# Four edge passes of a graph network: which gathered columns are copied row by row from SyncE, in how many passes, and how wide a copied row is

## The chip, the core and the metric

The kernel runs on one core of a Trainium2 chip. A core has five engines with queues of their own: TensorE (PE), VectorE (DVE), ScalarE (ACT), GpSimd (POOL) and SyncE (SP). SyncE computes nothing; it waits, loads numbers into its registers and issues DMAs. All DMAs, from SyncE and from GpSimd, run on the same 16 DMA engines. The metric is device microseconds of one execution; a smaller time is better.

## The reference, cut to what matters

Four layers of a graph network run on 6250 nodes with 128 numbers each and 206250 edges (src, dst). Every layer normalizes the nodes, computes something for every edge from the rows of its two nodes, and sums by node:

```python
# layer 0: softmax over the edges of a source, sum over the edges of a destination
scores = jnp.sum(query * key, axis=2)
e = jnp.exp(scores - segment_max(scores, src)[src])
alpha = e / segment_sum(e, src)[src] * cnt[src]
out = segment_sum(msg * alpha, dst)
# layer 1: edge softmax by destination (8 heads); layer 2: the same (4 heads), scores from two numbers a head
probs = e / denom[targets]
agg = segment_sum(probs * v[sources], targets)
# layer 3
agg = segment_sum(edge_weight[:, None] * x[row], col)
```

## The kernel before, in words

The kernel first sorts the edges by source and carries a payload along, and then walks all edges in five passes: pB by source, and pA, p1, p2 and p3 by destination (one for each layer). The edges, padded to 206336, lie in 128 partitions with T = 1612 columns each. A pass goes over the columns in **halves** of K = 13 columns; two halves (b = 0 and 1) make a **pair**, and a pass has 62 pairs, so 124 halves and 1612 columns.

What a half needs from the other node of each edge is **gathered**: `pass_pool` (L1413) issues for each column one indirect DMA, which brings 128 rows of a table in DRAM into the buffer of that half, 128x264 numbers in pA (table qm), 128x256 in p1 (kv), 128x132 in p2 (h), 128x128 in p3 (x). There are two buffers, one for each b. GpSimd waits for `free{b}` before it fills a buffer again; VectorE gives it after the last use of the buffer's rows, at L1503 to L1505, or in p1 at L1501.

What a half needs of its own destinations, the **near rows** (`region<-start_rows_by_dst`, in p2 `region<-start_ed`), is one plain DMA that SyncE issues (`near_load`, L1715) a pair ahead. ScalarE copies them (L1602), and VectorE spreads them by a scan (L1484). VectorE then does the products (L1514, L1569, L1577), a reduction (L1518), and the scan that sums along the sorted edges (L1584). ScalarE copies that scan's last column for the next half (L1677), lays out the result (L1678), and SyncE stores it (`pass_store`, L1706).

In two passes, p1 and p3, GpSimd does not gather every column. In every fourth pair the last column of half b = 1 is left out of its gathers (25 instead of 26 in that pair), and SyncE brings it. Its row numbers are known early: VectorE, TensorE and ScalarE put them into `numbers_i` before pass pA, one partition for a column. SyncE then does three things:

- at the top of a pair it loads its share of a column's 128 row numbers into registers (L1742, a TENSOR_LOAD: 32 numbers in each of four pairs),
- in each half it issues a plain DMA for each of 16 of these rows (`row_ahead`, L1738), from the table in DRAM to `rows_ahead`, also in DRAM, with a register as the row's address,
- when the 128 rows are there and the buffer is free, one DMA takes the column from `rows_ahead` into the buffer (`column_in_sp`, L1751).

The class `Ahead(pairs, at)` holds the spacing: `OFTEN = Ahead(4, 0)` has 15 columns in a pass, `SELDOM = Ahead(5, 15)` has 12 (its row numbers are computed in the kernel before too, but no pass uses them). SyncE's queue is in order; in a pair of p1 it reads: row numbers, then for each b the near rows of the next pair (wait on `made`), the column (if there is one and b is 0), 16 row copies, the bias load (L1710), the store (wait on `laid`).

Of the kernel before, what the change touches and what calls it, by code (L numbers as in the profile page):

```python
# [95 lines left out]
def graph_layers_kernel(nc, A, out):  # L96
    with ExitStack() as ctx:
# [5 lines left out]
        def S(name):  # L103
            if name not in sems:
                sems[name] = ctx.enter_context(nc.semaphore(name))
            return sems[name]
# [11 lines left out]
        def dram(name, shape, dt=F32):  # L118
            return nc.dram_tensor(name, shape, dt).ap()
# [199 lines left out]
        paya_dram = dram("payload_by_dst", [EP, PW])  # L319
        q0_t = dram("q0", [NN * P, D])  # L320
        k0_t = dram("k0", [NN * P, D])
        qm0_t = dram("qm0", [NN * P, 264])
        q1_t = dram("q1", [NN * P, D])
        kv1_t = dram("kv1", [NN * P, 2 * D])
        h2_t = dram("h2", [NN * P, D + 4])
        ed2_t = dram("ed2", [NN * P, 4])
        x3_t = dram("x3", [NN * P, D])
        ahead_t = dram("rows_ahead", [OFTEN.cols, P, 264])
        keyrow_t = [dram(f"keyrow{o}", [P, T], I16) for o in range(2)]

        qxb_t = dram("start_rows_by_src", [EP + NPAD, D])
# [55 lines left out]
        P2 = Pass("p2", H2, 32, True, h2_t, ed2_t, edx_t, 136)  # L387
        P3 = Pass("p3", 1, D, False, x3_t, None, None, D)
        passes = [PB, PA, P1, P2, P3]
        AHEAD = {P1: OFTEN, P3: OFTEN}  # L390
        for q in passes:
            q.ahead = AHEAD[q] if q in AHEAD else None
        for q in passes:
# [125 lines left out]
        def loads_sp(sp):  # L519
            n = [0]  # L520

            def load(dst, src):
                n[0] += 1
                sp.dma_start(dst, src).then_inc(S("loaded"), 16)

            def row(name):
                return A[name].rearrange("(a d) -> a d", a=1)

            sp.wait_ge(S("padded"), 4)
            full, rest = E // C, E % C  # L530
            with nc.allow_non_contiguous_dma(reason="the edge after each partition's run"):
                sp.dma_start(next_i[0:full - 1, :], A["dst"][0:full * C].rearrange("(p c) -> p c", c=C)[1:full, 0:1]).then_inc(S("ends_in"), 16)
                sp.dma_start(next_i[full - 1:full, :], A["dst"][full * C:full * C + 1].rearrange("(p c) -> p c", p=1)).then_inc(S("ends_in"), 16)
            for name, dst in (("src", X), ("dst", Y)):
                d = dst.bitcast(I32)
                sp.dma_start(d[0:full, :], A[name][0:full * C].rearrange("(p c) -> p c", c=C)).then_inc(S("ends_in"), 16)
                sp.dma_start(d[full:full + 1, 0:rest], A[name][full * C:E].rearrange("(p c) -> p c", p=1)).then_inc(S("ends_in"), 16)
            whole = N // P
            sp.dma_start(xsb[:, 0:whole, :], A["x"][0:whole * P, :].rearrange("(j p) w -> p j w", p=P)).then_inc(S("x_in"), 16)
            sp.dma_start(xsb[0:N - whole * P, whole, :], A["x"][whole * P:N, :]).then_inc(S("x_in"), 16)  # L540
            for j, nm in enumerate("kqm"):
                load(wcat0[:, j * D:(j + 1) * D], A["L0_gnn_W" + nm])
                load(bcat0[:, j * D:(j + 1) * D], row("L0_gnn_b" + nm).to_broadcast([P, D]))
            for j, nm in enumerate("qkv"):
                load(wcat1[:, j * D:(j + 1) * D], A["L1_gnn_W" + nm])
                load(bcat1[:, j * D:(j + 1) * D], row("L1_gnn_b" + nm).to_broadcast([P, D]))
            load(w1_0[:, :], A["L0_gnn_W1"])
            load(w2_0[:, :], A["L0_gnn_W2"])
            load(b2_0[:, :], row("L0_gnn_b2").to_broadcast([P, D]))
            with nc.allow_non_contiguous_dma(reason="a column of 128 values"):  # L550
                for j, nm in enumerate(("b1", "gamma", "beta")):
                    load(bncol[:, j:j + 1], A["L0_gnn_" + nm].rearrange("(p a) -> p a", a=1))
            sp.wait_ge(S("dummies"), DUMMIES)
            for j in range(2):
                load(we_wide[j * EF:(j + 1) * EF, WE_AT + j * 8:WE_AT + (j + 1) * 8], A["L1_gnn_We"])
            with nc.allow_non_contiguous_dma(reason="a column of 8 values, repeated"):
                load(be_col[:, :], A["L1_gnn_be"].rearrange("(a h) -> a h", a=1).to_broadcast([P // 8, 8]).unsqueeze(2))
            load(wo_1[:, :], A["L1_gnn_Wo"])
            load(bo_1[:, :], row("L1_gnn_bo").to_broadcast([P, D]))
            load(w_2[:, 0:D].rearrange("i (h o) -> i h o", h=H2), A["L2_gnn_W"].rearrange("h i o -> i h o"))  # L560
            for j, nm in enumerate(("src", "dst")):
                load(avec[:, j, :], A["L2_gnn_a_" + nm].rearrange("(a h) o b -> a (h o b)", a=1).to_broadcast([P, D]))
                load(w3raw[:, j, :], A[f"L3_gnn_W{j + 1}"])
                load(b3[:, j, :], row(f"L3_gnn_b{j + 1}").to_broadcast([P, D]))
            assert n[0] == NLOADS, n[0]

            for q in passes:
                sp.dma_start(q.ps[EP:EP + 1, :], ctz[:, 0:q.W]).then_inc(S("dummy_rows"), 16)
            edges_in(sp, (("dst", seg_i), ("src", oth_i[1])), S("edges_in"))

        NLOADS = 6 + 6 + 3 + 3 + 3 + 2 + 1 + 6
        NDUMMY = 5

# [432 lines left out]
        def edges_in(sp, what, sem):  # L1008

            full, rest = E // T, E % T  # L1010
            for name, dst in what:
                for a, z in ((0, full // 16 * 16), (full // 16 * 16, full)):
                    sp.dma_start(dst[a:z, 0:T], A[name][a * T:z * T].rearrange("(p t) -> p t", t=T)).then_inc(sem, 16)
                sp.dma_start(dst[full:full + 1, 0:rest], A[name][full * T:E].rearrange("(p t) -> p t", p=1)).then_inc(sem, 16)
# [719 lines left out]

        def row_ahead(sp, q, j, r, number):

            wd = q.tabs.shape[1]
            sp.dma_start(ahead_t[j, r:r + 1, 0:wd], q.tabs[bass.ds(number, 1), :]).then_inc(S(f"row_ahead{column_number(q, j) % 2}"), 16)  # L1738

        def numbers_of(q, j, a, z):  # L1740

# [16 lines left out]
        def pass_sp(sp, q):  # L1758
            for b in range(2):
                sp.sem_inc(q.s(f"sent{b}"), 16)  # L1760
            if q.near is not None:
                for nm in q.started:
                    sp.wait_ge(S(nm[0]), nm[1])
            for b in range(2):
                if q.near is not None:
                    near_load(sp, q, 0, b)
                if q is P1:
                    bias_load(sp, 0, b)

            if q.ahead:  # L1770
                sp.wait_ge(S("numbers"), 4)
                for nm in q.needs:
                    sp.wait_ge(S(nm[0]), nm[1])

            def two(i, last):
                if q is PB:
                    zeros_chunk_sp(sp, i)
                j = i // q.ahead.pairs if q.ahead else 0
                fetch = q.ahead and j < q.ahead.cols
                if fetch:  # L1780
                    a, z = part_of(q, i)
                    numbers = numbers_of(q, j, a, z)
                for b in range(2):
                    if not last and q.near is not None:
                        sp.wait_ge(*q.on("made", i * 6 + (3 * b + 1)))
                        near_load(sp, q, i + 1, b)
                    if brought(q, i, 1) and not b:
                        column_in_sp(sp, q, columns_ahead(q, i) - 1)
                    if fetch:
                        mid = (a + z) // 2  # L1790
                        for r in (range(a, mid), range(mid, z))[b]:
                            row_ahead(sp, q, j, r, numbers[r - a])
                    if not last and q is P1:
                        sp.wait_ge(S(f"bias_used{b}"), i + 1)
                        bias_load(sp, i + 1, b)
                    if q is PB and not b and i + 2 < NPAY:
                        payload_in(sp, i + 2)
                    if q is PB and b and i:
                        payload_out(sp, i - 1)
                    pass_store(sp, q, i, b)  # L1800
                if q is PB and last:
                    payload_out(sp, i)

            if q is PB:
                payload_in(sp, 0)
                payload_in(sp, 1)
            peeled = 2 if q is PB else 1
            for i in range(IT // 2 - peeled):
                two(i, False)
            for i in range(IT // 2 - peeled, IT // 2):  # L1810
                two(i, i == IT // 2 - 1)
# [586 lines left out]
```

## Time and profile before

| | |
|---|---|
| median of 3 runs | 11399.87 us (11397.88 to 11400.9) |
| the profiled execution | 11405.53 us |
| its span, first to last instruction | 11403.5 us |
| GpSimd busy | 72% of the span |
| VectorE / ScalarE busy | 63% / 47% |
| passes pB, pA, p1, p2, p3, first to last gather | 2011, 2014, 2025, 2011, 1992 us |

The five passes hold nearly nine tenths of the span; the rest is the sort, the tables and the ends of the layers. The last row of the table is the difference of two instruction starts, from the view of the gathers' line.

### The profile page before, as it was taken

To read this page: it belongs to the slowest core of one execution; us is meant where nothing else is said; L and a number is where in the kernel's file an instruction comes from. 1 tells how busy PE (TensorE), PEld (TensorE's weight loads), DVE (VectorE), ACT (ScalarE), POOL (GpSimd) and SP (SyncE) were. 2 spreads that over 40 slices of the span, in tenths; PEclk is the share of its full clock that TensorE was granted. 3 is DMA by queue.
4 is the path that set the end of the run, shared out by engine and by line. 5 is a ranking of instruction groups with operands and counts; after the bars stand their busy time and mean duration, and the time that the engine had idled before them with its cause. 6 is when DMAs were issued, how large, how long until landed. Compare 5 with 4: busy or idle time off the path is not lost.

```text
span 11403.5 us, 49869 instructions
## 1 busy us (share of the span) xinstructions
PE 958.1 (8%) x3313; PEld 677.5 (6%) x3313; DVE 7213.4 (63%) x6973; ACT 5406.0 (47%) x6327; POOL 8162.0 (72%) x8602
## 2 busy tenths in 40 slices
PE   4122222221000000030000001100000000000001
PEld 3111111110000000010000000000000000000001
DVE  8745555553888888859999997444545443333334
ACT  6244444442666666546666665333333333333332
POOL 2177777777777777667777776777777767777776
PEclk8555555555555555565555555555555555555555
DMA  8756666663666666646666665333333333333333
GB/s 306 274 195 202 204 204 200 205 200 112 212 214 213 213 214 211 200 145 222 223 221 224 221 225 173 89 113 113 110 113 110 113 96 105 108 108 106 106 108 98
DMA packets 918124, 1946.97 MB, mean 171 GB/s; under 512 B 336914, under 2 KB 552682, under 8 KB 917369
## 3 DMA queue, kind: packets, MB, share of 16 engines
q1 hardware_dynamic: 586976, 1132.18, 28.5%
q0 software_dynamic: 330704, 811.70, 25.1%
q14 instruction: 272, 2.22, 0.1%
q8 instruction: 28, 0.46, 0.0%
q10 hardware_dynamic: 144, 0.41, 0.0%
HBM read 1204.65 MB, written 741.68 MB: 171 GB/s over the span
## 4 chain that ended last, share of the span: by engine, by line
POOL 50%; issue 21%; DVE 14%; ACT 7%; DMA 5%; SPq 1%; PE 1%; POOLq 0%; DVEq 0%; ACTq 0%
POOL region L1413 47%; DVE work L1584 4%; ACT work L1678 3%; DVE psB L1484 3%; DMA region<-x,ix_s 2%; DVE psR L1569 2%; DVE psR L1577 2%; DMA region<-start_rows_by_dst 2%; POOL work L1920 1%; ACT psB L1615 1%; DVE region L686 1%; DVE region L687 1%; SPq L1742 1%; POOL start_rows_by_dst L1166 0%; POOL start_ed L1002 0%
## 5 line engine op out<-in xcount | busy, mean ns | idle before, releaser
L1584 DVE TENSOR_TENSOR_SCAN work<-work,psR 128x1792 f32<-128x1792 f32 (+2 forms) x496 | 1971.4, 3975 | 90.2 <-DVE ix_s L1503 54.6
L1413 POOL DMA_INDIRECT region<-kv,ix_s x1597 | 1511.0, 946 | 515.7 <-issue 481.5
L1413 POOL DMA_INDIRECT region<-qm,ix_s x1612 | 1524.1, 945 | 492.8 <-issue 490.5
L1413 POOL DMA_INDIRECT region<-k,ix_s x1612 | 1521.1, 944 | 491.3 <-issue 491.0
L1413 POOL DMA_INDIRECT region<-h,ix_s x1612 | 1520.9, 943 | 491.3 <-issue 489.1
L1413 POOL DMA_INDIRECT region<-x,ix_s x1597 | 1506.7, 943 | 498.0 <-issue 452.6
L1602 ACT COPY work<-region 128x1664 f32<-128x1664 f32 (+1 forms) x496 | 1162.4, 2344 | 1380.3 <-DMA region<-start_rows_by_dst 834.0
L1484 DVE TENSOR_TENSOR_SCAN psB<-psB,work 128x1792 f32<-128x1792 f32 (+1 forms) x496 | 1485.2, 2994 | 416.9 <-ACT psB L1615 379.8
L1678 ACT COPY work<-work 128x1664 f32<-128x1664 f32 (+2 forms) x496 | 1538.9, 3103 | 0.0
L1677 ACT COPY psR<-work 128x128 f32<-128x128 f32 (+2 forms) x496 | 189.5, 382 | 2439.0 <-DVEq L1585 2167.7
L1514 DVE TENSOR_TENSOR work<-region,psB 128x1664 f32<-128x1664 f32 x372 | 702.3, 1888 | 800.2 <-DMA region<-k,ix_s 527.8
L1569 DVE TENSOR_TENSOR psR<-region,psB 128x1664 f32<-128x1664 f32 x124 | 235.1, 1896 | 1230.7 <-DMA region<-x,ix_s 1230.7
L1615 ACT ACTIVATE psB<-restart 128x1792 f32<-128x1792 bf16 (+1 forms) x496 | 647.4, 1305 | 15.6
L1577 DVE TENSOR_TENSOR psR<-region,psR 128x1664 f32<-128x1664 f32 x248 | 467.0, 1883 | 212.5 <-ACT work L1656 212.5
L1532 DVE TENSOR_TENSOR s_max<-region,psB 128x52 f32<-128x52 f32 x124 | 30.4, 245 | 740.4 <-DMA region<-h,ix_s 740.4
L1518 DVE TENSOR_REDUCE psR<-work 128x52 f32<-128x1664 f32 (+1 forms) x248 | 469.9, 1895 | 8.7 <-DVE work L1514 0.2
L1656 ACT ACTIVATE work<-dd 128x56 f32<-128x56 f32 (+2 forms) x372 | 463.0, 1245 | 0.0
L1619 ACT ACTIVATE work<-restart 128x1792 f32<-128x1792 bf16 x248 | 417.7, 1684 | 0.0
L1311 PE MATMUL psR<-work,we_wide 128*128 128x384 f32 x620 | 326.2, 702 | 871.1 <-ACT work L1333 871.1
L1885 PE MATMUL psB<-work,ones 128*128 128x512 f32 x6 | 5.9, 1114 | 4069.4 <-DVEq L1821 4069.4
L1882 PE MATMUL psR<-cst,contT 128*128 128x128 f32 x4 | 1.6, 502 | 4120.1 <-DVEq L1843 4120.1
L1613 ACT COPY work<-psB 128x128 f32<-128x128 f32 (+1 forms) x492 | 156.9, 319 | 383.5 <-DVE s_max L1532 318.4
(343 smaller groups left out, 5054.3 us busy)
## 6 DMA issues: line engine op xcount, KB each, us to landing
region<-start_rows_by_dst SPq DMA_DIRECT2D x248, 832.0 KB
state_p<-work SPq DMA_DIRECT2D x124, 936.0 KB, 4.1
state_p<-work SPq DMA_DIRECT2D x124, 884.0 KB, 3.9
region<-start_rows_by_src SPq DMA_DIRECT2D x124, 832.0 KB
start_rows_by_dst<-zero_t SPq DMA_DIRECT2D x62, 1664.0 KB, 7.6
state_pA<-work SPq DMA_DIRECT2D x124, 832.0 KB, 4.9
state_p<-work SPq DMA_DIRECT2D x124, 832.0 KB, 3.5
start_rows_by_src<-zero_t SPq DMA_DIRECT2D x1, 59904.0 KB, 163.6
```

What stands on the lines that cost most here:

```text
L1413: g_.indirect_dma_start(to[b][:, k, 0:wd_s], None, q.tabs, bass.IndirectOffsetOnAxis(ap=ix_s[b][:, k:k + 1], axis=0))\
L1484: nc.vector.tensor_tensor_scan(near_ps[:, 0:m], near_ps[:, 0:m], q.zt[:, 0:m], 0.0, ALU.mult, ALU.add).then_inc(q.s("held"), 1)
L1514: nc.vector.tensor_tensor(q.prod, rs[:, :, 0:D], hv[:, :, 1:K + 1].rearrange("p f t -> p t f"), ALU.mult).then_inc(q.s("dotted"), 1)
L1518: c.did(nc.vector.tensor_reduce(s.rearrange("p h t -> p t h"), q.prod.rearrange("p t (h d) -> p t h d", h=H), AX.X, ALU.add))
L1569: c.did(nc.vector.tensor_tensor(bvv[:, :, 1:K + 1].rearrange("p f t -> p t f"), rs[:, :, 0:D], w.unsqueeze(2).to_broadcast([P, K, D]), ALU ...
L1577: c.did(nc.vector.tensor_tensor(bvh[:, :, 0:dh, 1:K + 1].rearrange("p h j t -> p t h j"), rs[:, :, off:off + D].rearrange("p t (h j) -> p ...
L1584: c.do(nc.vector.tensor_tensor_scan(q.st[:, 0:F * (K + 1)], decay_at(q, b)[:, 0:F * (K + 1)], summed[:, 0:F * (K + 1)], 0.0, ALU.mult, ALU ...
L1602: nc.scalar.copy(f_by_t(q.zt, q.HF)[:, :, 1:K + 1].rearrange("p f t -> p t f"), rows_d[b][:, :, :].rearrange("p t w -> p (t w)")[:, 0:K * ...
L1615: nc.scalar.activation(f_by_t(near_ps, q.HF), restart[q.o][:, bass.ds(n, 1), :].to_broadcast([P, q.HF, K + 1]), ACT.Exp).then_inc(q.s("mad ...
L1619: return nc.scalar.activation(f_by_t(decay_at(q, b), q.F), restart[q.o][:, bass.ds(n, 1), :].to_broadcast([P, q.F, K + 1]), ACT.Exp)
L1656: nc.scalar.activation(f_by_t(decay_at(q, b), F).rearrange("p (h j) t -> p h j t", h=H), heads(dd, q).unsqueeze(2).to_broadcast([P, H, dh ...
L1678: ins = nc.scalar.copy(pr[:, :, 0:F], stv[:, :, 1:K + 1].rearrange("p f t -> p t f"))
```

## The change

The change does three things. All four passes by destination use the spacing SELDOM, so every fifth pair (every tenth half) has 25 gathers instead of 26, and SyncE copies 12 columns in each of pA, p1, p2 and p3. A copied row is longer than the row of the table: 269, 257, 137 and 131 numbers in place of 264, 256, 132 and 128, and the source is taken from the table as one flat run, so the copy ends in the first numbers of the next row. Those counts are prime. The tables get one row more, which SyncE fills with zeros at the start in six small DMAs, and `rows_ahead` rows are 288 numbers wide. Only the table's own width is taken on into the buffer.

```diff
-        qm0_t = dram("qm0", [NN * P, 264])
+        qm0_t = dram("qm0", [NN * P + 1, 264])
...
-        ahead_t = dram("rows_ahead", [OFTEN.cols, P, 264])
+        ahead_t = dram("rows_ahead", [OFTEN.cols, P, 288])
...
-        AHEAD = {P1: OFTEN, P3: OFTEN}
+        AHEAD = {PA: SELDOM, P1: SELDOM, P2: SELDOM, P3: SELDOM}
+        COPIED = {PA: 269, P1: 257, P2: 137, P3: 131}
...
+            for t in (qm0_t, kv1_t, h2_t, x3_t):
+                w = t.shape[1]
+                for c in range(0, w, 144):
+                    n = min(144, w - c)
+                    sp.dma_start(t[NN * P:NN * P + 1, c:c + n], ctz[:, 0:n]).then_inc(S("dummy_rows"), 16)
...
-        NDUMMY = 5
+        NDUMMY = 5 + 6
...
         def row_ahead(sp, q, j, r, number):
-            wd = q.tabs.shape[1]
-            sp.dma_start(ahead_t[j, r:r + 1, 0:wd], q.tabs[bass.ds(number, 1), :]).then_inc(S(f"row_ahead{column_number(q, j) % 2}"), 16)
+            d, wd = q.tabs.shape[1], COPIED[q]
+            row = q.tabs.rearrange("n d -> (n d)")[bass.ds(number * d, wd)].rearrange("(a d) -> a d", a=1)
+            sp.dma_start(ahead_t[j, r:r + 1, 0:wd], row).then_inc(S(f"row_ahead{column_number(q, j) % 2}"), 16)
...
             if q.ahead:
                 sp.wait_ge(S("numbers"), 4)
+                sp.wait_ge(S("dummy_rows"), 16 * NDUMMY)
```

The changed lines move the later ones down: L1413 becomes L1419, L1706 L1712, L1715 L1721, L1738 L1745, L1742 L1749.

On GpSimd's queue, the loop over pass pA reads before (each pair the same, 26 gathers, over 62 turns):

```order
L1424 ISA
L1413 DMA region<-qm,ix_s 128x264 x26
L1424 REGISTER_ALU
L1424 COMPARE_AND_BRANCH
```

and after the change, two pairs stand ahead of a loop of 12 turns, and a turn has five pairs:

```order
L1419 DMA region<-qm,ix_s 128x264 x52
L1426 UNCONDITIONAL_BRANCH
L1426 ISA
L1419 DMA region<-qm,ix_s 128x264 x26
L1414 REGISTER_ALU
L1419 DMA region<-qm,ix_s 128x264 x26
L1414 REGISTER_ALU
L1419 DMA region<-qm,ix_s 128x264 x26
L1414 REGISTER_ALU
L1419 DMA region<-qm,ix_s 128x264 x26
L1414 REGISTER_ALU
L1419 DMA region<-qm,ix_s 128x264 x25
```

Of five pairs one has 25 gathers now; p2 changes in the same way, and p1 and p3 go from one in four to one in five.

On SyncE's queue, a pair of pass pA held only near rows and stores before:

```order
L1706 DMA state_pA<-work 128x1664
L1715 DMA region<-start_rows_by_dst 128x1664
L1706 DMA state_pA<-work 128x1664
L1715 DMA region<-start_rows_by_dst 128x1664
```

and its first pair reads now (the row copies go on, twelve in this half, and the ISA row ahead of each is the work on its address):

```order
L1721 DMA region<-start_rows_by_dst 128x1664 x2
L1749 TENSOR_LOAD numbers_i
L1721 DMA region<-start_rows_by_dst 128x1664
L1745 ISA
L1745 DMA rows_ahead<-qm 1x269
L1745 ISA
L1745 DMA rows_ahead<-qm 1x269
```

The load of the row numbers now stands ahead of the near rows of b = 0 in pA and p2 too, and the row copies stand behind the near rows and ahead of the store.

The row copies themselves have another shape. In p1 a copy is sixteen pieces of 16 numbers before:

```order
L1742 TENSOR_LOAD numbers_i
L1715 DMA region<-start_rows_by_dst 128x1664
L1738 ISA
L1738 DMA rows_ahead<-kv 16x16
L1738 ISA
L1738 DMA rows_ahead<-kv 16x16
```

and in p3 16x8; after the change they are 1x257 and 1x131. Counted over the program there are 3840 copies before (1920 in p1, 1920 in p3) and 6144 after (1536 in each of four passes).

## Rows read from the trace of the kernel before

**Rows 1.** The page: busy time of the engines over the whole span.
```profile
PE 958.1 (8%) x3313; PEld 677.5 (6%) x3313; DVE 7213.4 (63%) x6973; ACT 5406.0 (47%) x6327; POOL 8162.0 (72%) x8602
```
**Rows 2.** The gathers' line: ns min/median/max, then first and last start.
```profile
L1413 POOL DMA_INDIRECT region<-qm,ix_s x1612: 940/946/958, 2804.1 to 4818.0; - x180
L1413 POOL DMA_INDIRECT region<-h,ix_s x1612: 940/944/969, 7201.3 to 9212.2; - x180
L1413 POOL DMA_INDIRECT region<-kv,ix_s x1597: 940/946/1040, 5011.6 to 7037.0; - x200
L1413 POOL DMA_INDIRECT region<-x,ix_s x1597: 940/944/957, 9312.9 to 11305.1; - x200
```
**Rows 3.** Waits within pass pA (2900 to 4700 us): us, times, longest.
```profile
POOL region L1413 <- issue: 438.7, 1440, 0.3
ACT work L1602 <- DMA region<-start_rows_by_dst: 309.6, 111, 3.6
ACT psR L1677 <- DVEq L1585: 291.9, 111, 3.2
DVE work L1514 <- DMA region<-qm,ix_s: 207.0, 111, 2.0
```
**Rows 4.** Waits within pass p2 (7300 to 9100 us).
```profile
ACT psR L1677 <- DVEq L1585: 671.4, 111, 6.4
DVE s_max L1532 <- DMA region<-h,ix_s: 656.2, 111, 8.0
```
**Rows 5.** Waits within pass p3 (9400 to 11200 us).
```profile
DVE psR L1569 <- DMA region<-x,ix_s: 1103.7, 112, 10.3
```
**Rows 6.** Waits of GpSimd within pass p1 (5011 to 7052 us).
```profile
POOL region L1413 <- DVEq L1501: 34.2, 27, 1.8
```
**Rows 7.** Pass p1 in order of time, all engines (idle before in brackets).
```profile
5518.73 4.12 DVE L1584 TENSOR_TENSOR_SCAN work<-work,psR 128x1904 f32<-128x1904 f32 x1
5522.94 0.17 ACT L1676 COPY psR<-m_ext 128x8 f32<-128x8 f32 x1 [1.62 <-DVEq L1585]
...
5534.92 4.12 DVE L1584 TENSOR_TENSOR_SCAN work<-work,psR 128x1904 f32<-128x1904 f32 x1
5537.71 3.05 ACT L1602 COPY work<-region 128x1664 f32<-128x1664 f32 x1 [6.31 <-DMA region<-start_rows_by_dst]
...
5552.50 4.12 DVE L1584 TENSOR_TENSOR_SCAN work<-work,psR 128x1904 f32<-128x1904 f32 x1
...
5556.71 0.17 ACT L1676 COPY psR<-m_ext 128x8 f32<-128x8 f32 x1 [0.46 <-DVEq L1585]
```
**Rows 8.** Pass p1, the chain that ended last, in order of time.
```profile
5526.94 0.32 SPq L1706
5527.27 0.05 issue
5527.31 3.71 SPq L1742
5531.02 0.03 issue
5531.05 6.58 DMA region<-start_rows_by_dst
```
**Rows 9.** Pass p1, the first and the last scan (VectorE, in order of time).
```profile
5041.16 4.12 DVE L1584 TENSOR_TENSOR_SCAN work<-work,psR 128x1904 f32<-128x1904 f32 x1
...
7052.77 4.12 DVE L1584 TENSOR_TENSOR_SCAN work<-work,psR 128x1904 f32<-128x1904 f32 x1
```
**Rows 10.** SyncE by line: the row copies, zero rows and row numbers, ns min/median/max.
```profile
L1738 SPq DMA_DIRECT2D rows_ahead<-kv x1920: 492/492/2007, 5019.3 to 6993.9; - x192
L568 SPq DMA_DIRECT2D state_p<-ctz x3: 246/252/253, 42.5 to 43.1; - x3
L1742 SPq TENSOR_LOAD <-numbers_i x120: 1867/3512/3914, 5013.2 to 11221.7; - x120
```
**Rows 11.** SyncE's queue in order of time, in p1.
```profile
5531.56 10.63 SPq L1738 DMA_DIRECT2D rows_ahead<-kv  x16
5542.23 0.58 SPq L1710 DMA_DIRECT2D pay<-payload_by_dst  x1
5544.53 0.33 SPq L1706 DMA_DIRECT2D state_p<-work  x1
5546.41 11.14 SPq L1738 DMA_DIRECT2D rows_ahead<-kv  x16
```
**Rows 12.** Pass p1 by the view of windows (busy us and count by engine, DMA share).
```profile
5011.00:7052.00 2041.00, 2.06 (x3) 1.03 (x4) 1870.74 (x1240) 1399.88 (x1482) 1511.27 (x1598) 0.50 0.68 221
```
**Rows 13.** DMA of pass p1: all packets, then SyncE's queue.
```profile
DMA packets 193795, 450.99 MB, mean 221 GB/s; under 512 B 93184, under 2 KB 110976, under 8 KB 193712
q1 hardware_dynamic: 117024, 240.82, 34.9%
```

More of the change, by code:

```diff
@@ L321, in graph_layers_kernel @@
         k0_t = dram("k0", [NN * P, D])
-        qm0_t = dram("qm0", [NN * P, 264])
+        qm0_t = dram("qm0", [NN * P + 1, 264])
         q1_t = dram("q1", [NN * P, D])
-        kv1_t = dram("kv1", [NN * P, 2 * D])
-        h2_t = dram("h2", [NN * P, D + 4])
+        kv1_t = dram("kv1", [NN * P + 1, 2 * D])
+        h2_t = dram("h2", [NN * P + 1, D + 4])
         ed2_t = dram("ed2", [NN * P, 4])
-        x3_t = dram("x3", [NN * P, D])
-        ahead_t = dram("rows_ahead", [OFTEN.cols, P, 264])
+        x3_t = dram("x3", [NN * P + 1, D])
+        ahead_t = dram("rows_ahead", [OFTEN.cols, P, 288])
         keyrow_t = [dram(f"keyrow{o}", [P, T], I16) for o in range(2)]
```

## The prediction

> **What bounds the kernel now.** I read the page first. No engine is busy all the time; GpSimd is busiest with 72% [rows 1]. That share is a mean over stages with different limits, so I went on to each pass by destination.
>
> The gathers' line [rows 2] gives the pace. In p2, 1612 gathers start within 9212.2 - 7201.3 = 2010.9 us, 1.248 us from one to the next, of which 0.944 is the gather itself and the rest the queue's own gap. In pA it is 2013.9 us, or 1.250. In p3, 1597 gathers take 1992.2 us, again 1.248. The same pace over three tables of different width says that GpSimd issues without a stop there. The waits agree: within pA GpSimd has only the "issue" gap of 0.3 us [rows 3], and VectorE waits for gathers, 207.0/111 = 1.9 us in each half in pA, 656.2/111 = 5.9 in p2 [rows 4], 1103.7/112 = 9.9 in p3 [rows 5]. So **pA, p2 and p3 are bound by GpSimd's queue**, and a gather taken from it is worth 1.25 us. The kernel holds its own proof: p3 has 15 gathers fewer than p2 and is 18.7 us shorter from first to last gather, 1.247 for each.
>
> **p1 is different.** Its gathers spread over 2025.4 us although there are only 1597: at the same pace they would need 1994, and GpSimd waited 34.2 us for free buffers [rows 6]. Here VectorE and ScalarE turn in a loop, 16.19 us from scan to scan (5518.73 to 5534.92), against 103 x 1.25 / 8 = 16.1 us that GpSimd needs for a half. And some halves are longer: the next scan is at 5552.50, 17.58 us later [rows 7]. The chain of waits shows what came between: SyncE's store, then the load of row numbers (3.71 us), then the near rows (6.58 us until landed), and only then ScalarE's copy [rows 8]. Without that branch ScalarE would have begun its next copy at 5522.94 + 16.19; it was about 1.4 us late. Over the whole pass the 124 scans spread over 2011.6 us [rows 9], where 123 x 16.19 = 1991.4; the **excess is 20.2 us**.
>
> **The change part by part.**
>
> *pA and p2, 12 gathers less each.* 12 x 1.25 = **-15.0 us in each pass**, provided that what stands behind GpSimd keeps up. A half must come in 129 x 1.25 / 10 = 16.1 us in place of 16.25, 0.13 less, and VectorE has 1.9 and 5.9 us of waiting in a half to give. What is late next there is still the gather.
>
> *p1 and p3, 3 gathers more each.* p3: 3 x 1.25 = **+3.75 us**. In p1 the gathers' own pace goes from 16.10 to 16.13 us a half, still under the loop's 16.19, so I cost them at nothing; the cover is the 34.2 us of waiting, and 3.75 us if it were gone.
>
> *The load of row numbers, now in pA and p2 too, ahead of the near rows.* The row shows 3.51 us in the median for 32 numbers [rows 10]; now a pair takes 25 or 26. If its time goes with the count it is 2.8 us, if not 3.5; I take 2.8, since one instruction that is 1.87 to 3.91 us long is no fixed cost, and keep 3.5. In pA the near rows of b = 0 go out so much later. ScalarE waits for them in every half already, 309.6/111 = 2.8 us, but then it waits again, 291.9/111 = 2.6 us, for VectorE's scan [rows 3]. The delay eats this second wait (2.8 against 2.6) and VectorE's 1.9 us behind it cover the rest, also at 3.5. Cost: nothing; without cover it would be 60 pairs by up to 0.9 us. In p2 that second wait is 6.0 us.
>
> *The same load in p1, shorter.* This is the branch that makes the excess. With 0.7 us less in front of the near rows, the late half above would be 0.7 instead of 1.4 us late, and the smaller delays would vanish. Bounds: all 20.2 us go, or none. I take half, **-10 us**: it is near what 0.7 of 1.4 leaves, and at 16.13 against 16.19 GpSimd's queue stands right behind the loop.
>
> *The row copies on SyncE.* Before, sixteen copies take 10.6 to 11.1 us, 0.66 to 0.70 us each, of which the DMA instruction is 0.492 [rows 10, 11]. They were sixteen pieces; now they are one. The zero rows at L568, also one piece of up to 576 bytes, were issued in 0.25 us [rows 10]. So a copy should take 0.70 - 0.24 = 0.46 us, and 12.8 copies a half 5.9 us instead of 11.2; if the piece count does not matter, 9.0. Either way it is less than the 16.1 us of a half, so SyncE reaches its store in time, and in pA and p2, where it only waited before, the copies hide. In p1 SyncE is busy in most of the half (copies from 5531.56 to 5542.19, store at 5544.53, copies again from 5546.41), so the relief is on the side of the -10, which it is part of.
>
> *The bytes.* Now 6144 rows are copied, of 524 to 1076 bytes. Before, a row put one small piece on each of the 16 DMA engines; now it is a single piece. In p1 the 16 engines were 68% busy over 2041 us for 451 MB in 193795 packets [rows 12, 13]: 22,200 us of engine time, 0.115 us a packet, or 0.051 us for 1028 bytes at their mean rate. So 12.8 rows are 0.65 to 1.5 us of work in a half of 16 us, even if all of it falls on one engine. The Trainium skill, "DMA: Bandwidth & Descriptors", section "Why a DMA increments its semaphore by 16 and not by 1", says that a DMA runs on the largest number of engines up to 16 that divides its slowest dimension, and from SyncE on the lowest-numbered ones; by that rule a run of a prime count stays whole, and every copied row goes to the same engine. By it the load above is on that one engine, which goes from 68% to between 72 and 77%; spread out it would be under half a point on each. In the order of the queue the copies stand behind the near rows, and the last of them are done some 10 us before the next near rows. I cost it at nothing.
>
> *Small things.* Six more zero rows at the start are 6 x 0.25 to 0.29 = 1.6 us of SyncE at 43 us, ahead of edge loads that are used after the sort: nothing, 1.6 if not. The wait for the zero rows ends long before pA. Eighteen more column loads lie in SyncE's idle time.
>
> **The sum** is -15.0 - 15.0 + 3.75 - 10 = **-36.3 us**. Against the profiled execution's 11405.5 that is 11369.3; the median of the runs shown stands 5.7 us below it, so 11363.6 by that. About 0.2% (23 us) is what a measurement of this kernel can tell from no change.
>
> **The rivals.**
>
> *B: p1 gives nothing.* The excess may come from the near rows' own landing (6.58 us beside a DMA share of 0.68) and not from the 0.7 us, and then GpSimd's three more gathers cost up to 3.75. For it: only some halves are late although every pair has the load. Against: the late half's chain goes right through the load. Sum -26.3 to -22.5: 11373.6 to 11377.
>
> *C: pA keeps part of its near-row delay.* The waits of 2.6 and 1.9 us hold 4.5 us of delay. If the load of row numbers stays at 3.5 us and near rows land 1.2 us later than now, because copies run beside them, it is 4.7, and 60 pairs lose 0.2 us each: +12. Sum -24.3: 11375.6; together with B -14.3 to -10.5: 11386 to 11389. For it: pA moves as many bytes as p1 and has wider copies. Against: in p1, where copies run today, near rows land no later than in 6.6 us.
>
> *D, the other side: one DMA engine holds up p1.* If the pieces on one engine stand in front of the near rows, these land later by up to the 1.5 us worked out above. In p1 a half behind the load of row numbers has no slack, and others have 0.46 to 1.6 us [rows 7]. Price: 60 pairs x 1.5 = +90, less 26.3: +64, or 11464. It decides from 26.3/60 = 0.44 us a pair on. The rule of the skill cited above puts all copies on one engine, which this needs; against it speak the order of the queue and 10 us without copies before each near load.
>
> *E: the copy is as dear to issue as before.* Then SyncE has 9.0 us of copies in a half, and p1's relief is smaller: -30, 11370. The shapes 1x269 and 1x257 and the 0.25 us of the one-piece rows speak against it. It stays inside my range.
>
> **How the numbers follow.** Forecast (with E) 0.75, B 0.10, C 0.08, D 0.07. The likeliest gives 11363.6. Its best end is all of the excess gone: -15 - 15 + 3.75 - 20.2 = -46.5, or 11353.4; 11350 allows for the three runs' own spread of 3 us. The upper end takes in B and C together, 11389. D and any that is not on my list lie outside. Faster by over 0.2% means below 11377.1: the forecast, B, and a little of C, 0.82; the rest of C and half-effects 0.11; slower, D, 0.07.
>
> **What would show each step.** In the changed profile: 1600 gathers in each of the four passes, from first to last gather about 1999 us in pA and 1996 in p2 and p3, 2010 to 2020 in p1; GpSimd waiting for nothing in pA, p2 and p3. Copies on SyncE near 0.25 us each, some 6 us for 13. Packets of SyncE's queue down by about 108,000 (2 x 16 x 3840 pieces and their signals away, 2 x 6144 and 18 column loads back). The load of row numbers at about 2.8 us. ScalarE in pA waiting longer for near rows but less for the scan. I am wrong if pA or p2 does not shorten by 14 to 16 us, if GpSimd there starts to wait for buffers, or if near rows in p1 land later than now.

## The result and the profile after

The changed kernel takes **11543.4 us** (median of 6 runs, 11537.5 to 11547.7) beside 11399.4 for the kernel before on the same chip: a ratio of 1.0126, 95% interval 1.0113 to 1.0139. It is slower by 144 us, 1.3%, where 11363.6 was forecast.

The pace of each pass comes first, from the gathers' line of the profile after (ns min/median/max, then first and last start); it answers to [rows 2].

```profile
L1419 POOL DMA_INDIRECT region<-qm,ix_s x1600: 940/946/963, 2804.8 to 4865.4; - x178
L1419 POOL DMA_INDIRECT region<-kv,ix_s x1600: 940/946/1033, 5061.3 to 7183.5; - x178
L1419 POOL DMA_INDIRECT region<-h,ix_s x1600: 940/944/962, 7348.6 to 9344.5; - x178
L1419 POOL DMA_INDIRECT region<-x,ix_s x1600: 940/944/961, 9445.7 to 11441.6; - x178
```

From first to last gather, p2 went from 2010.9 to 1995.9 us (-15.0) and p3 from 1992.2 to 1995.9 (+3.7), as forecast. But pA went from 2013.9 to 2060.6 (+46.7) and p1 from 2025.4 to 2122.2 (+96.8). The two passes with large near rows lost 143.5 us, and p2 and p3 give back 11.3 of it. The four passes together are 132.2 us longer; the whole span of the profiled execution grew by 135.5 (11403.5 to 11539.0). A single gather is as long as before. So GpSimd waited there. Its waits within pA (2900 to 4700 us, as in [rows 3]) say for what:

```profile
ACT work L1608 <- DMA region<-start_rows_by_dst: 573.6, 108, 8.9
POOL region L1419 <- issue: 410.1, 1341, 0.5
DVE psB L1490 <- ACT psB L1621: 196.3, 108, 2.9
ACT psR L1683 <- DVEq L1591: 115.2, 73, 2.5
POOL region L1419 <- DVEq L1511: 72.3, 55, 2.8
```

In this window GpSimd now waits for buffers (72.3 us), VectorE waits for ScalarE (196.3), and ScalarE waits longer for near rows (573.6 in place of 309.6) and less for the scan (115.2 in place of 291.9). In p1 (5061 to 7200 us) GpSimd waits four times as long for buffers as the 34.2 us of [rows 6]:

```profile
POOL region L1419 <- DVEq L1507: 136.2, 50, 4.0
```

Two instructions of SyncE, by line, answer to [rows 10]:

```profile
L1749 SPq TENSOR_LOAD <-numbers_i x240: 1732/7192/7703, 2802.3 to 11358.2; - x120
L1745 SPq DMA_DIRECT2D rows_ahead<-qm x1536: 538/556/1104, 2808.8 to 4820.8; - x192
```

The load of row numbers takes **7.19 us** in the median where it took 3.51, although it brings 25 or 26 numbers and not 32. And it isn't evenly so. Four loads one after the other in pA, whose shares begin at the numbers 25, 51, 76 and 102 of a column:

```profile
L1749 SPq TENSOR_LOAD <-numbers_i x1: 7240/7240/7240, 3524.2 to 3524.2; - x1
L1749 SPq TENSOR_LOAD <-numbers_i x1: 7370/7370/7370, 3558.4 to 3558.4; - x1
L1749 SPq TENSOR_LOAD <-numbers_i x1: 3997/3997/3997, 3592.9 to 3592.9; - x1
L1749 SPq TENSOR_LOAD <-numbers_i x1: 7215/7215/7215, 3624.8 to 3624.8; - x1
```

Those that begin at 0 or 76 take some 4 us, those at 25, 51 and 102 some 7.2. (The very first load of each pass, from 0, takes only 1.7 to 1.9 us, and 1.9 to 2.1 in the kernel before; why is open.) The chain that ended last in a stretch of pA (3540 to 3600 us) goes through one of them:

```profile
3557.99 0.33 SPq L1712
3558.31 0.05 issue
3558.36 7.37 SPq L1749
3565.73 0.03 issue
3565.76 4.62 DMA region<-start_rows_by_dst
3570.38 0.02 issue
3570.42 0.04 issue
3570.46 0.04 ACT work L1608
3570.50 2.84 issue
3573.34 0.35 ACT psR L1683
3573.68 2.98 ACT work L1684
```

This is the chain of [rows 8] with 7.37 us in place of 3.71. The near rows themselves land quickly after it (4.62 us). ScalarE's copy of the scan starts at 3573.34, 18.8 us after the one at 3554.54 of the half before.

The page's line on SyncE's DMA queue, after:

```profile
q1 hardware_dynamic: 478988, 1135.74, 28.1%
```

Its packets fell from 586976 by 107,988, what one piece in place of sixteen makes; 108,000 was forecast. The rows do go out whole.

### The profile page after: what moved, and what is told of

Its sections match the earlier page's. It is cut to its first block, busy times and chain, and to the rows that moved or that the text cites. A ratio compares the mean times of both kernels' runs of the same rounds, so it can differ in the third digit from the quotient of the medians.

```text
span 11539.0 us, 56711 instructions
## 1 busy us (share of the span) xinstructions
PE 962.7 (8%) x3313; PEld 683.4 (6%) x3313; DVE 7217.9 (63%) x6973; ACT 5389.3 (47%) x6327; POOL 8144.6 (71%) x8584
## 4 chain that ended last, share of the span: by engine, by line
POOL 37%; DVE 20%; issue 18%; ACT 12%; DMA 7%; SPq 5%; PE 1%; DVEq 0%; POOLq 0%; ACTq 0%
POOL region L1419 34%; ACT work L1684 7%; DVE work L1590 6%; DVE psB L1490 6%; SPq L1749 5%; DMA region<-start_rows_by_dst 3%; ACT psB L1621 2%; DMA region<-x,ix_s 2%; DVE psR L1575 2%; POOL work L1928 1%; DVE psR L1579 1%; DVE psR L1583 1%; DVE region L692 1%; DVE region L693 1%; ACT psR L1683 1%
## 5 line engine op out<-in xcount | busy, mean ns | idle before, releaser
L1419 POOL DMA_INDIRECT region<-kv,ix_s x1600 | 1513.4, 946 | 610.0 <-issue 473.8
L1419 POOL DMA_INDIRECT region<-qm,ix_s x1600 | 1511.8, 945 | 551.9 <-issue 470.4
L1419 POOL DMA_INDIRECT region<-k,ix_s x1612 | 1521.1, 944 | 491.3 <-issue 490.7
L1419 POOL DMA_INDIRECT region<-x,ix_s x1600 | 1509.4, 943 | 499.0 <-issue 455.7
L1419 POOL DMA_INDIRECT region<-h,ix_s x1600 | 1509.5, 943 | 487.9 <-issue 487.0
```

What stands on the lines that cost most here:

```text
L1419: g_.indirect_dma_start(to[b][:, k, 0:wd_s], None, q.tabs, bass.IndirectOffsetOnAxis(ap=ix_s[b][:, k:k + 1], axis=0))\
```

## Experiments

Two theories stood at the start. **L:** the load of row numbers is slow where its share begins off a multiple of four, and it stands ahead of the near rows. **R**, the prediction's rival: whole rows on one DMA engine hold up the near rows. Four kernels were run against each other and against the kernel before.

**aligned.** The starts of the shares alone are rounded down to multiples of four:

```diff
-            return P * (i % n) // n, P * (i % n + 1) // n
+            return P * (i % n) // n // 4 * 4, P * (i % n + 1) // n // 4 * 4
```

> The change, but each pair's share of row numbers begins at a multiple of four (starts 0, 24, 48, 76, 100 in place of 0, 25, 51, 76, 102). Theory L (the load of row numbers takes 7.2 us where its first number is off such a boundary, and that late near-row load is the whole loss): every load takes 3 to 4 us, pA is bound by GpSimd again (first to last gather about 1999 us), p1 about 2025, total 11370 to 11390. Theory R (whole rows on one DMA engine make the near rows late): the loads are shorter but the near rows still land late, total above 11480.

Measured: 11382.9 us against 11403.3 before, ratio 0.9981 (0.9972 to 0.9991). The loads are 3.5 us again:

```profile
L1749 SPq TENSOR_LOAD <-numbers_i x240: 1494/3499/3927, 2807.9 to 11217.9; - x120
L1419 POOL DMA_INDIRECT region<-kv,ix_s x1600: 943/949/1043, 5007.6 to 7036.4; - x178
```

The whole loss is gone with this one line, and rows are still whole. p1 takes 2028.8 us, about as before the change, and pA 2003.3, where about 1999 was expected. (In this profiled execution every gather took 3 ns more than in the others, in pB too, where nothing changed; over 1600 gathers that is 5 us in a pass, and its span of 11400 us is above the runs' median. aligned_pieces, below, has 1998.3 in pA and 2025.1 in p1.)

**pieces.** The change with the old copy of the table's own row:

```diff
-            d, wd = q.tabs.shape[1], COPIED[q]
-            row = q.tabs.rearrange("n d -> (n d)")[bass.ds(number * d, wd)].rearrange("(a d) -> a d", a=1)
-            sp.dma_start(ahead_t[j, r:r + 1, 0:wd], row)
+            wd = q.tabs.shape[1]
+            sp.dma_start(ahead_t[j, r:r + 1, 0:wd], q.tabs[bass.ds(number, 1), :])
```

> The change, but the copies are of the table's own row, so that they split in pieces again; shares of row numbers as in the change. Theory L: the loads stay at 7.2 us in three of five pairs, total within 15 us of the change's 11543. Theory R: total falls by 100 us or more.

Measured: 11538.2 us, ratio to before 1.012 (1.0103 to 1.0137). That is about the change's time, with rows in pieces. Theory R falls. But the passes are not the same as in the change:

```profile
L1419 POOL DMA_INDIRECT region<-qm,ix_s x1600: 940/946/962, 2800.8 to 4871.7; - x178
L1419 POOL DMA_INDIRECT region<-kv,ix_s x1600: 940/946/1035, 5069.9 to 7182.2; - x178
```

From first to last gather pA takes 2070.9 us, 10.3 more than in the change, and p1 2112.3, 9.9 less. The next experiment shows what differs between the two tables.

**aligned_pieces.** Both edits together.

> Both at once: starts at multiples of four, and rows in pieces. Against the run that only moves the starts it prices the whole rows by themselves. Theory L: within 10 us of it, either side (a copy is issued in 0.49 us in pieces and 0.56 us whole). Theory R: faster by 50 us or more.

Measured: 11382.6 us, ratio 0.9982 (0.9972 to 0.9991), the same as aligned. The shape shows in what SyncE needs to issue a copy. In pieces, by line:

```profile
L1744 SPq DMA_DIRECT2D rows_ahead<-qm x1536: 701/729/1531, 2807.5 to 4757.8; - x192
L1744 SPq DMA_DIRECT2D rows_ahead<-kv x1536: 492/492/1786, 5001.0 to 6974.1; - x192
```

264 numbers split into twelve pieces of 22 and are issued in 0.73 us, 256 into sixteen of 16 in 0.49 us, and the change's 269 as one in 0.56 us. So a prime count saves 0.17 us a copy in pA (and about as much in p2, whose 132 split in twelve too) and costs 0.06 in p1 and p3. With quick loads none of it shows in the time. With loads of 7 us it goes the way of the two passes above: pA, with dearer copies in pieces, is longer there, and p1, with cheaper ones, is shorter, and the two nearly cancel in the total. That reading rests on one profile of each kernel.

**before_whole.** The kernel before, with whole rows of 257 and 131 numbers (the same copy as in the change, and its zero rows).

> The kernel before (p1 and p3, every fourth pair, loads of 32 numbers), with copies of 257 and 131 numbers in one piece. Theory L: the loads stay at 3.3 to 3.9 us, copies take 0.56 us each, and the time is within 10 us of before, if anything above it, since 16 copies take 12.3 us of a half of 16.2 us in p1. Theory R: p1 longer by 50 us or more.

Measured: 11408.1 us, ratio 1.0004 (0.9995 to 1.0014). One piece on its own neither gains nor costs anything that can be told from this; p1 took 2028.5 us in the profile, 3.1 more than before.

**probe.** What does the load itself cost, by its start and its count? p3 has no near rows and slack on SyncE, so there the shares were cut in many ways:

```diff
+            cuts = [(0, 25, 51, 76, 102), (0, 24, 48, 72, 96), (0, 28, 56, 84, 108), (0, 25, 49, 73, 97), (0, 26, 50, 74, 98), (0, 27, 51, 75, 99),
+                    (0, 24, 48, 72, 96), (0, 32, 64, 96, 112), (0, 32, 64, 96, 124), (0, 30, 62, 94, 126), (0, 31, 63, 95, 127), (0, 20, 52, 84, 116)]
```

> Measures the load of row numbers by itself. In pA, p1 and p2 as in the run with starts at multiples of four; in p3, where near rows don't exist and GpSimd sets the pace, the 60 loads take shares of other starts and counts (starts at every remainder of four, counts from 1 to 32), and only their durations are read. Theory S (the start's remainder decides): all loads whose start is a multiple of four take 3.0 to 4.2 us at 24 to 32 numbers, whatever the count's remainder; all others about 0.28 us a number, 6.7 to 9 us at 24 to 32 numbers. Theory N (the count's remainder decides): 24 numbers are quick from any start, 25 and 26 slow from any start.

One column's first four shares also load one to four numbers more than they use, which gives counts of 25 to 28 from aligned starts. Measured, by the load's line within narrow windows of one execution. The eight rows are, in order: 24 numbers from 0, 25 from 0, 32 from 64, 4 from 124; then 24 from 49, 24 from 26, 24 from 27, 32 from 30.

```profile
L1749 SPq TENSOR_LOAD <-numbers_i x1: 3246/3246/3246, 9456.7 to 9456.7; - x1
L1749 SPq TENSOR_LOAD <-numbers_i x1: 3583/3583/3583, 9779.1 to 9779.1; - x1
L1749 SPq TENSOR_LOAD <-numbers_i x1: 3685/3685/3685, 10486.5 to 10486.5; - x1
L1749 SPq TENSOR_LOAD <-numbers_i x1: 491/491/491, 10712.4 to 10712.4; - x1
...
L1749 SPq TENSOR_LOAD <-numbers_i x1: 6801/6801/6801, 9811.2 to 9811.2; - x1
L1749 SPq TENSOR_LOAD <-numbers_i x1: 6783/6783/6783, 9972.2 to 9972.2; - x1
L1749 SPq TENSOR_LOAD <-numbers_i x1: 6781/6781/6781, 10133.3 to 10133.3; - x1
L1749 SPq TENSOR_LOAD <-numbers_i x1: 8522/8522/8522, 10777.3 to 10777.3; - x1
```

The start's remainder decides (theory S). 24 numbers take 3.25 us from a multiple of four and 6.8 from any other start; counts of 25, 26 and 27 from such a start take only 3.5 to 3.9. From a multiple of four, eight numbers more (32 in place of 24) add 0.44 us; off it, 1.7 us, or 0.22 a number. Starts such as 20, 28, 52 and 84, multiples of four and not of eight, are as quick (32 numbers from 20 take 3.69 us). The numbers are four bytes each, so the boundary comes every 16 bytes of the row. Behind other instructions the same load is longer: its median is 3.66 us in p1 of aligned, for 24 or 28 numbers, and 3.25 in p3.

**after_late.** The change with the load moved behind the near rows of b = 0:

```diff
-                if fetch:
-                    a, z = part_of(q, i)
-                    numbers = numbers_of(q, j, a, z)
                 for b in range(2):
...
                     if fetch:
+                        if not b:
+                            a, z = part_of(q, i)
+                            numbers = numbers_of(q, j, a, z)
                         mid = (a + z) // 2
```

> The change with one thing moved: the load of row numbers stands behind the near rows of b = 0 and the column, right ahead of the row copies. The loads stay at 7.2 us. Theory P (the loss came from the place ahead of the near rows): near rows of b = 0 go out at once; what is left is that SyncE then has 7.3 us of load and 13 copies of 0.77 us ahead of a store, 17.3 us against a half of 16.2, so the store and the near rows behind it are about 1 to 2 us late in three of five pairs: 11380 to 11440. If the place did not matter: 11543.

Measured: 11404.2 us against 11404.9 before, ratio 1.0000 (0.9990 to 1.0009). The loads are as slow as in the change (7.1 us in the median), yet the loss of 144 us is gone. In the profile pA takes 1998.9 us from first to last gather, but p1 2050.6. SyncE's DMAs in order of time show why; the load stands between the first two rows and fills 5415.69 to 5423.85:

```profile
5415.22 0.43 SPq L1721 DMA_DIRECT2D region<-start_rows_by_dst  x1
5424.03 8.88 SPq L1745 DMA_DIRECT2D rows_ahead<-kv  x12
5432.96 0.38 SPq L1716 DMA_DIRECT2D pay<-payload_by_dst  x1
5433.39 0.44 SPq L1712 DMA_DIRECT2D state_p<-work  x1
5433.88 0.43 SPq L1721 DMA_DIRECT2D region<-start_rows_by_dst  x1
```

From one issue of near rows to the next SyncE has no pause, and it takes 18.7 us, more than the 16.19 of a half. So the place of the load made most of the loss, but a slow load costs time in p1 from the new place too; aligned_late, below, shows how much.

**before_late.** The kernel before with the same move alone.

> The kernel before with the same move alone. Prices the term of the prediction on p1: if the excess of 20.2 us over the loop of 16.19 us comes from the load ahead of the near rows, p1 from first to last scan is 1991 to 1996 in place of 2011.6 and the time is 15 to 20 us below before; if it comes from the near rows' own landing, there is no gain (within 5 us).

Measured: 11388.9 us, ratio 0.9987 (0.9978 to 0.9996), 16 us faster. p1's gathers spread over 2008.8 us in place of 2025.4, and its scans over 1995.0 in place of 2011.6. So 16.6 of the 20.2 us of p1's excess did come from the load's place.

**best.** Both cures, and rows of 272, 256, 144 and 128 numbers, which divide into sixteen pieces:

```diff
-        COPIED = {PA: 269, P1: 257, P2: 137, P3: 131}
+        COPIED = {PA: 272, P1: 256, P2: 144, P3: 128}
```

> Every fifth pair in all four passes; starts at multiples of four; the load behind the near rows; and rows of 272, 256, 144 and 128 numbers, which divide into sixteen pieces. Copies take 0.49 us in all passes. pA and p2 15 us shorter each, p3 3.75 longer, p1 15 to 20 shorter: 11353 to 11360. If near rows' landing and not the load makes p1's excess: 11373.

Measured: 11361.6 us, ratio 0.9961 (0.9947 to 0.9975), 43 us faster than the kernel before and 1.6 us above the expected range. p1 takes 2006.7 us from first to last gather.

**aligned_late.** The same with the change's prime counts.

> Starts at multiples of four and the load behind the near rows, with the change's whole rows of 269, 257, 137 and 131 numbers. Against the run with sixteen-piece rows (0.49 us a copy in place of 0.56) it prices the prime counts alone. If SyncE has room in a half (3.7 + 13 x 0.77 + about 1.5 = 15.2 us of 16.2), the same 11361 within 5; if its queue is at its end in p1, 5 to 15 us slower than it.

Measured: 11361.1 us against 11401.2 before, ratio 0.9964 (0.9950 to 0.9977). The same time within the intervals; copies at 0.56 us in place of 0.49 still fit in the half.

This run completes a square of four, all with the change's spacing and its prime counts. Each is given by its distance to the kernel before of its own rounds:

| | load ahead of the near rows | load behind them |
|---|---|---|
| starts off the boundary | +144 us (the change) | -1 (after_late) |
| starts at multiples of four | -20 (aligned) | -40 (aligned_late) |

So slow loads cost 165 us ahead of the near rows and still 39 behind them, nearly all in p1 (2050.6 us beside 2006.3).

**often_all.** If SyncE has room, four passes can use the closer spacing: 15 columns in each, with shares of 32.

```diff
-        AHEAD = {PA: SELDOM, P1: SELDOM, P2: SELDOM, P3: SELDOM}
+        AHEAD = {PA: OFTEN, P1: OFTEN, P2: OFTEN, P3: OFTEN}
...
-                        mid = (a + z) // 2
+                        mid = a + 13
```

> Every fourth pair in all four passes (15 columns each, 32 numbers a load, starts 0, 32, 64, 96), the load behind the near rows, 13 copies in half 0 and 19 in half 1, rows of 272, 256, 144 and 128 numbers in sixteen pieces. By 1.25 us a gather: pA and p2 18.7 us below before, p3 as before, p1 at its loop, 17 to 19 below: 11349 to 11352. The rival is that SyncE's queue is full in p1 and pA (3.7 + 32 x 0.70 + 2.5 = 28.6 us of 32.2 in a pair) and stores come late there: above 11365.

Measured: **11349.3 us** against 11401.2, ratio 0.9954 (0.9940 to 0.9967): 52 us faster than the kernel before, 194 faster than the change.

```profile
L1419 POOL DMA_INDIRECT region<-qm,ix_s x1597: 942/946/962, 2803.8 to 4798.8; - x200
L1419 POOL DMA_INDIRECT region<-kv,ix_s x1597: 940/946/1042, 4994.3 to 7000.2; - x200
L1419 POOL DMA_INDIRECT region<-h,ix_s x1597: 940/944/989, 7164.3 to 9157.1; - x200
```

Against [rows 2], pA is 18.9 us shorter, p1 19.5 and p2 18.1. The sum of these, 56.5, is a little more than the 52 of the whole; the spans of the two profiled executions differ by 54.5.

## Why the prediction was wrong

**The step that failed** is the price of "the load of row numbers". The prediction took 2.8 us, with 3.5 as its upper bound, because 32 numbers took 3.5 and fewer could not take more. The trace of before had 120 loads, but every one of them began at 0, 32, 64 or 96. The change moved the starts to 0, 25, 51, 76 and 102, and a load from a start that is no multiple of four cost 7.2 us. The bound was taken from rows of the same instruction with other operands, and only the count was looked at. The Trainium skill, "Runtime: NRT & Kernel Launch", section "Instruction fetch mechanics", puts a TENSOR_LOAD, of registers from HBM, at about 200 ns a register even in bulk. The loads here read SBUF; those from a start off the boundary come near that figure (6.8 us for 24 numbers, 0.22 us for each added one), those from a multiple of four lie well under it (3.25 us for 24, 0.055 for each added one), and the measurement decides. By the page's figure 25 numbers would have been an estimate of 5 us, over the 4.5 us of waits that had to hide the load in pA.

**What followed from it** was in the text, and its arithmetic held. Two of its signs of being wrong came in: pA grew by 46.7 us instead of shrinking, and GpSimd waited there for buffers. The slack in pA was given as 2.6 + 1.9 = 4.5 us over a load that had none in front; at 7.2 us, 2.7 are uncovered. Thirty-six of pA's 60 loads begin off the boundary. pA took 2060.6 us in place of 1998.9, so 61.7/36 = 1.7 us for each. From scan to scan a late half there takes 18.2 to 19.0 us, some 2.1 to 2.9 over the 16.1 of the gathers, as the 2.7 says; the mean loss is smaller since the halves between run at 15.8 us, faster than the gathers, and catch up. In p1 there is neither slack nor catching up: 2108.7 us from first to last scan, over the loop's 1991.4, is 117/36 = 3.3 us each. In p2 the loads were as slow (7.25 us in the median) and cost nothing: its waits of 6.0 and 5.9 us in a half hold that too.

**p1's gain of 10 us** failed at the same step, even where starts are right: 24 numbers take 3.25 us where 32 take 3.69, and in p1 itself the load's median is 3.66 us in aligned and was 3.62 before, so the shorter share relieves nothing (aligned: p1 as before). The idea behind the term, that this load makes the excess, was right, and its upper bound nearly: with the load out of the way p1 gave back 16.6 us of the 20.2 (before_late), and 19.5 in often_all.

**pA and p2 by -15.0, p3 by +3.75:** p2 -15.0 and p3 +3.7 in the change itself, pA -15.0 once the load was out of the way (after_late: 1998.9 from first to last gather).

**The copies' issue** was priced too low: 0.56 us and not 0.25, and 0.77 us from one to the next, not 0.46. The L568 rows, which gave the 0.25, write from SBUF to an address fixed in the program; a copy takes its address from a register and reads DRAM. Which of the two makes the difference wasn't tried. 13 copies are 10 us and not 6; rival E, which left them at 0.70 us, was nearer. With quick loads it cost nothing that shows. In p1 of the change it seems to have cost some (pieces, with cheaper copies there, is 9.9 us shorter in p1), and in p1 of after_late it fills SyncE's half together with the load.

**Rivals.** D, the one that ended slower, had the right place (near rows late in p1, from 0.44 us a pair on) and the wrong cause: whole rows alone change nothing (before_whole, pieces). That they gather on one engine, as the rule of the Trainium skill cited there has it ("DMA: Bandwidth & Descriptors", section "Why a DMA increments its semaphore by 16 and not by 1"), can't be read from this profile; if they do, it has no price here that can be told. C named the same branch in pA but allowed 0.2 us a pair. What was missing is that the load's own time could grow. B, that p1 gives nothing, is what is left once starts are aligned: -20.4 us in aligned, beside B's -22.5 to -26.3.

## What to carry to other kernels

When a change cuts the same work into other shares, ask of each instruction not only how many elements it now has but where it starts; a duration in the trace holds for the starts seen in the trace. An instruction of a queue engine that nobody waits for directly still sets the time of every DMA behind it: put register loads behind the transfers that others wait for, not ahead of them. And a stall that a change would enlarge is worth pricing by itself: moving one load in the kernel before gave 16 us, the whole change with its starts aligned 20.

## What the runs showed that was not expected

- SyncE's load of 4-byte numbers from SBUF into registers: 24 numbers in 3.25 us from a start that is a multiple of four, 6.8 us from any other (remainders 1, 2 and 3 alike); 32 numbers in 3.69 and 8.5 us; four numbers in 0.49 us.
- Issue of a DRAM-to-DRAM row copy with a register address: sixteen pieces 0.492 us, one piece 0.556 us, twelve pieces 0.73 us. The cost does not rise with the number of pieces: of these three, sixteen are the cheapest.
- In the chains shown, near rows behind a late issue landed no later than before: 4.6 us in pA of the change, while gathers went on at their pace and with copies issued beside them, and 6.6 in [rows 8].
- The load behind the issue of large near rows is itself longer: in p1 of the kernel before its median is 3.62 us, in before_late 4.46, with the same starts and counts. Why is open.
